# Third adjacency product of pairs one to three: seven block products by the squared matrix, transposed back in the next pair's first product

**Profile.** How to read it: one execution, slowest core, us unless ns; L and a number is a source line. 1 busy time by engine, 2 the same in 40 slices (tenths; PEclk the granted TensorE clock), 3 DMA queues, 4 the chain that set the end, 5 groups by cost and what they waited for, 6 DMA issues and landing times.

```text
span 981.5 us, 14408 instructions
## 1 busy us (share of the span) xinstructions
PE 966.2 (98%) x5279; PEld 846.3 (86%) x5279; DVE 650.9 (66%) x1442; ACT 429.9 (44%) x788; POOL 35.2 (4%) x34
## 2 busy tenths in 40 slices
PE   9999999999999999999999999999999999999994
PEld 7888998889888898888988898898988889898894
DVE  7765557454575545754766656877776786877987
ACT  6353403433044331352434445455454555455765
POOL 0000200002000020000000001001010000100000
PEclk9999999999999999999999999999999999999998
DMA  8000000101011010104600000000000000000001
GB/s 306 1 1 1 13 32 18 69 1 44 0 43 43 0 43 1 61 26 143 232 2 0 1 1 1 0 2 22 1 1 22 0 22 0 22 1 22 1 1 65
DMA packets 11287, 31.01 MB, mean 32 GB/s; under 512 B 1120, under 2 KB 2400, under 8 KB 11232
## 3 DMA queue, kind: packets, MB, share of 16 engines
q1 hardware_dynamic: 11232, 30.30, 8.4%
HBM read 22.95 MB, written 7.34 MB: 31 GB/s over the span
## 4 chain that ended last, share of the span: by engine, by line
PE 95%; DVE 3%; ACT 1%; issue 1%; DVEq 0%; ACTq 0%
PE ps L1192 24%; PE ps L848 19%; PE ps L824 11%; PE ps L826 11%; PE ps L825 11%; PE ps L1030 9%; PE ps L1245 3%; PE ps L1265 2%; PE ps L866 2%; PE ps L1113 1%; PE ps L1022 1%; PE ps L1307 1%; DVE stats L1689 1%; PE ps L1339 1%; PE ps L1308 0%
## 5 line engine op out<-in xcount | busy, mean ns | idle before, releaser
L848 PE MATMUL ps<-adj,t 128*128 128x512 f32 x480 | 112.9, 390 | 0.0
L848 PEld LDWEIGHTS ps<-adj,t 128*128 128x128 f32 x480 | 89.3, 188 | 18.0
L1030 PE MATMUL ps<-s,adj 128*128 128x256 f32 x768 | 94.1, 284 | 0.0
L1030 PEld LDWEIGHTS ps<-s,adj 128*128 128x128 f32 x768 | 92.6, 192 | 0.0
L824 PE MATMUL ps<-adj,node 128*128 128x512 f32 x216 | 84.5, 391 | 0.1
L826 PE MATMUL ps<-adj,node 128*128 128x512 f32 x216 | 84.3, 390 | 0.0
L825 PE MATMUL ps<-adj,node 128*128 128x512 f32 x216 | 84.3, 390 | 0.0
L1610 ACT ACTIVATE gates_x<-ps,lb 128x258 f32<-128x258 f32 (+1 forms) x156 | 66.5, 508 | 40.3 <-PE ps L1192 40.2
L1610 ACT ACTIVATE gates<-ps,lb 128x512 f32<-128x512 f32 (+2 forms) x117 | 66.7, 647 | 37.9 <-PE ps L1192 28.7
L848 PE MATMUL ps<-sx,t 128*128 128x512 f32 x360 | 83.2, 389 | 0.0
L848 PEld LDWEIGHTS ps<-sx,t 128*128 128x128 f32 x360 | 67.6, 188 | 14.0
(11 more groups left out here) (250 smaller groups left out, 1819.2 us busy)
## 6 DMA issues: line engine op xcount, KB each, us to landing
xb<-in_x SPq DMA_DIRECT2D x7, 1024.0 KB, 4.9
sx_raw<-in_adj_t SPq DMA_DIRECT2D x8, 512.0 KB, 8.6
adj_raw<-in_adj_t SPq DMA_DIRECT2D x8, 512.0 KB, 7.8
out<-xb SPq DMA_DIRECT2D x7, 512.0 KB, 2.6
xn<-xb SPq DMA_DIRECT2D x3, 1024.0 KB, 4.0
xb<-xn SPq DMA_DIRECT2D x6, 512.0 KB, 6.9
xb<-in_x SPq DMA_DIRECT2D x2, 512.0 KB, 5.4
lw_raw<-in_wih_t SPq DMA_DIRECT2D x1, 1024.0 KB, 11.3
```

The costliest lines, as they stand in the source:

```text
L848: last = pe.matmul(dst, t7[:, B_BLOCK[v], a, tile], A_BLOCK[v](b, t), start=start and t == 0 and (a, b) == (HI, HI), stop=t == QUARTER - 1 ...
L1030: last = pe.matmul(dst, adj[:, a, m, nt:nt + P], s3[:, b, m, :, :].rearrange("p j c -> p (j c)"), start=(m == 0 and t == 0 and (a, b) == ( ...
```

**Old kernel.**

- time, median of three (lowest to highest): 983.54 us (983.18 to 983.77)
- profiled execution: its own time, its span: 983.22 us, 981.5 us
- granted TensorE clock, mean: 0.996
- PE busy: 966.2 us (98%), 5279 matmuls
- PEld (weight loads, beside PE): 846.3 us (86%)
- DVE, ACT, POOL busy: 650.9 us (66%), 429.9 us (44%), 35.2 us (4%)
- chain that ended last: PE 95%, DVE 3%
- L1030, `a3`: 768 matmuls of 256 columns: 94.1 us, idle before 0.0
- L848, block products: 840 matmuls of 512 columns: 112.9 and 83.2 us, idle before 0.0

**Reference program.**

```python
def _slconv(x, adj, S, W):                       # S is adj
    support = jnp.einsum('bnf,fh->bnh', x, W)
    weighting = adj * S                          # adj squared, element by element, 1024 x 1024
    return jnp.einsum('nm,bmh->bnh', weighting, support)

h = relu(_slconv(x, adj, adj, W1))               # 128 -> 256 features
h = relu(_slconv(h, adj, adj, W2))               # 256 -> 512
g = _slconv(h, adj, adj, W3)                     # 512 -> 128: the third product by squared adj
x = layernorm(x + g)                             # 8 batch elements of 1024 x 128
# then two plain graph convolutions, four short LSTMs per element and a second layernorm
```

**Change tried.** In pairs one to three (not in the last, which keeps `a3`) the third product is done like the other two. The `W3` output of both elements is turned by the same sixteen transposes (`flip`), in other places; ScalarE writes the blocks, VectorE makes four block sums, seven low parts and the sums of the outputs, and TensorE does seven block products under the name `s`. The outputs then stand transposed in SBUF (`a3_out`); sixteen new transposes (`back`) turn them, two blocks after `P1` and two after `P5` of the next pair's first product, and VectorE adds the four banks onto the rows, ahead of the statistics.

```diff
+        MM_TAIL = (MM_MIDDLE + seven(1)[:3] + ["flip 0 0", "flip 0 1"] + seven(1)[3:] + MM_H2
+                   + ["flip 1 0", "1 s3 1", "s P1", "flip 1 1"] + seven("s")[1:])
...
                 def adjacency(e):
                     lo_done(f"{e} B11")
-                    signals(block_product(bank(f"{e} a"), 1, True), f"{e} P1")
+                    signals(block_product(bank(f"{e} a"), 1, True, e), f"{e} P1")
+                    if e == "s":
+                        flip_half(1, 1)
                     lo_done(f"{e} T1")
...
+                    if e == 1 and not last_pair:
+                        flip_half(0, 0)
+                        flip_half(0, 1)
...
+                def transposed(dst, src):
+                    for t in range(4):
+                        last = pe.transpose(dst[:, t * F:(t + 1) * F], src[:, t * P:(t + 1) * P], ident_f[:])
+                    return last
+
+                def flip_half(e, half):
+                    lo_done(f"{e} s3t {half}")
+                    signals(transposed(bank(f"flip {e} {half}"), s3t[:, e, half * BANK:(half + 1) * BANK]),
+                            f"flip {e} {half}")
+
+                def back_block(name):
+                    signals(transposed(bank(f"back {name}"), c_block("s", name, "raw")), f"back {name}")
...
                     pe.wait_ge(a_lo, reached_before("lo", it, "n T4"))
                     signals(block_product(bank("x a"), 1, True), "x P1")
+                    pe.wait_ge(a_lo, reached_before("lo", it, "s C22 sum"))
+                    back_block("C12")
+                    back_block("C22")
                     signals(block_product(bank("x e"), 5, True), "x P5")
+                    pe.wait_ge(a_hi, reached_before("hi", it, "s C11"))
+                    back_block("C11")
+                    pe.wait_ge(a_lo, reached_before("lo", it, "s C21 sum"))
+                    back_block("C21")
                     signals(block_product(bank("x b"), 6, True), "x P6")
                     signals(block_product(bank("x c"), 3, True), "x P3")
                     lo_done("x r")
                     signals(block_product(bank("x b"), 7, False), "x P7")
...
+                if last_pair:
+                    (turns and a3 as before)
+                else:
+                    flip_half(1, 0)
+                    s3_product(1, 1)
+                    adjacency("s")
...
# ScalarE, end of a pair
+                    flip_raw(1, 0)
+                    block_hi("s", "B11")
+                    sum_hi("s", "T1")
+                    sum_hi("s", "T2")
+                    sum_hi("s", "T3")
+                    flip_raw(1, 1)
+                    part_p1("s")
+                    block_hi("s", "B21")
+                    sum_hi("s", "T4")
...
# VectorE, start of a pair
-                    pair_sums(it - 1, lambda name: reached("lo", it, name), counted)
+                    for name in BACK:                       # C12, C22, C11, C21
+                        e, half = 0 if name[2] == "2" else 1, int(name[1]) - 1
+                        mm_done(f"back {name}")
+                        if name == "C12":
+                            dve.wait_ge(xp_in, it * 32)
+                        counted(f"sum {name}")
+                        rows = xp[:, e, half * QUARTER:(half + 1) * QUARTER, :].rearrange("p t c -> p (t c)")
+                        nc.vector.tensor_tensor(rows, rows, bank(f"back {name}"), ALU.add).then_inc(a_lo, 1)
+                    own_done("sum C21")
                     row_stats(pair_rows(), stats_at(it - 1))
                     q_sum("x")
                     row_aggregates(pair_rows(), stats_at(it - 1))
...
# r_sum("x"), inverse_root, c_sum("x", "C12") and so on, as before
...
# VectorE, end of a pair
+                    t1_sum("s")
+                    block_lo("s", "B11")
+                    s3t_copy(1, 1)
+                    t2_sum("s")
+                    block_lo("s", "T1")
+                    t3_sum("s")
+                    block_lo("s", "B22")
+                    t4_sum("s")
+                    block_lo("s", "T2")
+                    block_lo("s", "T3")
+                    block_lo("s", "B21")
+                    q_sum("s")
+                    block_lo("s", "T4")
                     dve.wait_ge(xp_in, it * 32 + 16)
                     mm_done("1 s3 1")
                     x_lo_of("B11")
+                    r_sum("s")
                     x_lo_of("B22")
                     x_lo_of("B21")
                     for v, name in enumerate(X_DIFFS):
                         dve.wait_ge(x_diff, it * len(X_DIFFS) + (2, 4, 3, 4)[v])
                         block_lo("n", name)
+                    c_sum("s", "C12")
+                    c_sum("s", "C22")
+                    c_sum("s", "C21")
```

More of the change, by code:

```diff
@@ L99, in build @@
         from_a11 = sb("from_a11", [P, 2, BANK], F32, s3t_at)
+        a3_out = sb("a3_out", [P, 4, BANK], F32, s3t_at)
+        S3_AT = {"B22": node_at, "T3": node_at + 4 * KB, "B11": r2_at, "T1": r2_at + 4 * KB, "T2": r2_at + 8 * KB,
+                 "B21": r2_at + 12 * KB, "T4": big_at + 28 * KB}
+        s7 = {v: sb(f"s7_{v}", [P, 2, BANK], F32R, at) for v, at in S3_AT.items()}
+        s7_raw = {v: sb(f"s7_{v}_raw", [P, BANK], F32, at + 4 * BANK) for v, at in S3_AT.items()}
         tile_sum = sb("tile_sum", [P, N], F32, s3t_at + 4 * N)
@@ L240, in w1_names @@
             return [f"{e} w1 {u}" for u in range(u0, u1)]
[L243 to L247, removed]
+        MM_MIDDLE = (h2_names(0, 0, 0, K3) + h2_names(0, 1, 0, 2) + ["0 s3 0"] + h2_names(0, 1, 2, K3)
+                     + w1_names(1, 0, 2) + ["0 s3 1"] + w1_names(1, 2, 4))
+        MM_H2 = h2_names(1, 0, 0, K3) + h2_names(1, 1, 0, 2) + ["1 s3 0"] + h2_names(1, 1, 2, K3)
+        MM_TAIL = (MM_MIDDLE + seven(1)[:3] + ["flip 0 0", "flip 0 1"] + seven(1)[3:] + MM_H2
+                   + ["flip 1 0", "1 s3 1", "s P1", "flip 1 1"] + seven("s")[1:])
+        MM_TAIL_LAST = (MM_MIDDLE + seven(1) + MM_H2
+                        + ["turn 0 0", "turn 1 0", "1 s3 1", "turn 0 1", "turn 1 1", "a3 first"]
+                        + [f"a3 {u}" for u in range(A3)])
         PLAIN = ["0 C11", "0 C12", "0 C21", "0 C22"]
         MM_FIRST = ["x0 0", "x0 1", "x1 0", "x1 1"] + w1_names(0, 0, 4) + PLAIN + MM_TAIL
-        MM_NEXT = (["x P1", "x P5", "x P6", "x P3", "x P7", "x P2"] + w1_names(0, 0, 2) + ["x P4"]
-                   + w1_names(0, 2, 4) + seven(0) + MM_TAIL)
+        MM_START = (["x P1", "back C12", "back C22", "x P5", "back C11", "back C21", "x P6", "x P3", "x P7", "x P2"] + w1_names(0, 0, 2) + ["x P4"]
+                    + w1_names(0, 2, 4) + seven(0))
+        MM_NEXT, MM_LAST = MM_START + MM_TAIL, MM_START + MM_TAIL_LAST
         def c_names(e, *names):
@@ L261, in build @@
         X_H1 = ["x C12", "x C22", "0 h1 0", "0 h1 1", "x C11", "x C21", "0 h1 2", "0 h1 3", "w2 w3", "S1"] + PLAIN
-        HI_ONE = (["1 raw 0", "1 raw 1", "1 B11", "1 T1", "1 raw 2", "1 raw 3", "1 T2", "1 B22", "1 p1", "1 T4",
-                   "1 T3", "1 B21"] + hi_second(1, *C_ORDER) + ["s3 0 0", "s3 1 0", "s3 0 1", "s3 1 1"])
-        HI_X = ["n B11", "n B22", "n B21", "n T1", "n T2", "n T3", "n T4"]
+        HI_H1 = ["1 raw 0", "1 raw 1", "1 B11", "1 T1", "1 raw 2", "1 raw 3", "1 T2", "1 B22", "1 p1", "1 T4",
+                 "1 T3", "1 B21"]
         FROM_A11 = ["from a11 0", "from a11 1"]
-        HI_TAIL = HI_ONE + HI_X + FROM_A11
+        HI_TAIL = (HI_H1 + ["s raw 0 0", "s raw 0 1", "s B22"] + hi_second(1, *C_ORDER)
+                   + ["s raw 1 0", "s B11", "s T1", "s T2", "s T3", "s raw 1 1", "s p1", "s B21", "s T4", "n B11",
+                      "n B22", "n B21", "n T1", "n T2", "n T3", "n T4", "s C11"])
         HI_FIRST = (PRE + X_H1 + ["S2"] + h2_names(0, 0, 0, K3) + ["S3"] + h2_names(0, 1, 0, 2) + ["S4"]
@@ L272, in build @@
         HI_NEXT = HI_START + hi_second(0, *C_ORDER) + HI_TAIL
-        HI_LAST = HI_START + hi_second(0, *C_ORDER) + HI_ONE + ["n x"] + FROM_A11
+        HI_LAST = (HI_START + hi_second(0, *C_ORDER) + HI_H1 + hi_second(1, *C_ORDER)
+                   + ["s3 0 0", "s3 1 0", "s3 0 1", "s3 1 1", "n x"] + FROM_A11)
         LO_C = ("C12 sum", "C12", "C22 sum", "C22", "C11", "C21 sum", "C21")
@@ L282, in build @@
         LO_ONE = (["1 T1 sum", "1 B11", "0 s3t 1", "1 T2 sum", "1 T1", "1 T4 sum", "1 T2", "1 T3 sum", "1 B22", "1 q",
-                   "1 T3", "1 B21", "1 T4", "1 r"] + lo_second(1, *LO_C) + ["s3 0 0", "s3 1 0", "1 s3t 1", "s3 0 1", "s3 1 1"])
-        LO_X = ["n B11", "n B22", "n B21", "n T1", "n T2", "n T3", "n T4"]
+                   "1 T3", "1 B21", "1 T4", "1 r"] + lo_second(1, *LO_C))
         X_DIFFS = ("T1", "T2", "T3", "T4")
-        LO_TAIL = LO_ONE + LO_X
+        LO_TAIL = LO_ONE + ["s T1 sum", "s B11", "1 s3t 1", "s T2 sum", "s T1", "s T3 sum", "s B22", "s T4 sum", "s T2",
+                            "s T3", "s B21", "s q", "s T4", "n B11", "s r", "n B22", "n B21", "n T1", "n T2", "n T3",
```

(151 more changed lines are left out.)

**Predicted.** TensorE was taken to bound the stretch. From 983.5 us, 7.6 us of TensorE time saved over three pairs came off and 4.5 us of new waits for `r` were added: 980.4 us, range 977.0 to 983.5 us.

**Effect.** Change in run time: +0.61%.

The changed kernel takes 989.33 us (989.1 to 989.58) against 983.39 us before it (medians of four runs each): 1.0061 times as long, 95% interval 1.0048 to 1.0073. The forecast was 980.4 us. The profiled execution took 989.35 us, with a span of 987.4 us, at a mean granted clock of 0.995; before the change it was 0.996.

A forecast was written before the change was run, and what follows sets the result against it.

The forecast's parts named there:

- TensorE bounds the stretch, and a shorter product shortens it: End of a pair into the next: TensorE matmuls follow without idle time, so TensorE time removed, less new VectorE waits, counts.
- the gain: Per pair on TensorE: 23.19 us of `a3` removed, 19.25 us of block products and 1.40 us of turns added; net 2.54 us.
- the sum had 1.40: Next pair's first product: four blocks turned back on TensorE at 0.35 us each, 1.40 us added a pair.
- The seventh product of the next pair waits for the sum `r` behind the statistics: Next pair's first product: `P7` waits for `r` behind the statistics on VectorE, some 1.5 us a pair, 4.5 us in all.
- The forecast's own two times: Next pair's first product: `r` ready at about 13.8 us, TensorE reaching `P7` at 12.4 us.
- The blocks of the new product come just in time: `s` product: no wait for its blocks; VectorE has about 22 operations of 0.65 us in 22 us.
- the way to a slower kernel: `s` product: late chains for `P1`, `P5`, `P6`, some 2 us a pair, about 986.5 us; slower by over 0.2% given 0.12.

**Why the prediction was wrong.**

The kernel became 5.9 us slower, 989.3 against 983.4 us, where 980.4 us had been forecast. The main cause: four of VectorE's block sums and low parts for the new product ran at the same time as four subtractions on GpSimd and took 1.27 to 1.78 us each instead of 0.69; that made the second and third block product of the new product start 0.76 and 1.88 us late, in each of three pairs, 7.9 us in all. With the subtractions moved from GpSimd to VectorE alone the kernel took 982.2 us, and with them left on GpSimd but begun after the fourth block product (and two output sums taken earlier) 981.0 us.

Point by point:

- *TensorE bounds the stretch, and a shorter product shortens it.* This held. But the gain was put at 2.54 us a pair, and about 2.1 came. In the kernel whose subtractions began later, a middle pair took 119.56 us from first product to first product (249.70 to 369.26), 1.23 of them the wait for `r`; that leaves 118.33, where the kernel before took 120.43 (134.41 to 254.84). Part of what is missing is the new transposes: two groups of eight took 0.79 us each and the product behind the first group 2.85 us instead of 2.72, together over 1.7 us where the sum had 1.40. The rest is not split up.
- *The seventh product of the next pair waits for the sum `r` behind the statistics, 1.5 us a pair.* This held, at 1.23 us: `r` ended 13.77 us after the start of that product (255.52 to 269.29), where 13.8 was forecast, and TensorE without the wait would have come to `P7` after 12.6 instead of 12.4. (The forecast's own two times differ by 1.4, not 1.5.) But moving `r` alone did not win the time back. With `q` and `r` taken ahead of the statistics the kernel still took 988.8 us: VectorE stood idle 1.3 us ahead of them, and the `W1` products then waited up to 1.0 us for `C12`. With the subtractions on VectorE and the aggregates and the inverse root, 2.9 us of work, put off behind `C12` and `C22`, the wait was gone, and the kernel took 978.6 us instead of the 982.2 with the subtractions moved alone.
- *The blocks of the new product come just in time, with VectorE at about 0.65 us an operation.* This is the step that failed. The chain is just in time when an operation takes 0.69 us: without GpSimd beside it neither product waits. But at this place in the kernel before, VectorE's operations beside GpSimd took 0.69 us with one operand in PSUM, and those with both operands in SBUF ran, but for their first 0.2 us, while GpSimd was idle. GpSimd starts its subtractions when the last `W3` product is done, which is also when these sums begin, and nothing in the sum asked what a VectorE operation costs then: the wait for these blocks stood at nothing, and it was 2.64 us a pair. The forecast even named the way to a slower kernel (late chains, some 2 us a pair, 986.5 us) without looking for what would make it happen.

The Trainium skill, "SBUF — State Buffer", section "Who interferes with whom", states that a VectorE instruction with two SBUF inputs contends with a GpSimd instruction that reads SBUF, because its second input comes through the read interface the two engines share, and that one with at most one SBUF input, outside the two-port modes, does not. The trace agrees on both: beside a running GpSimd subtraction a copy from PSUM took 0.69 us, an operation on two SBUF tiles up to 1.78 us, and the subtraction itself 1.74 instead of 1.29 us. In the back-to-back stretch each engine then started one operation every 1.70 us (VectorE at 235.32, 237.01, 238.71 and 240.41, GpSimd at 236.50 and 238.20).

From one first product to the next the first middle pair went from 120.43 to 122.24 us, 1.81 us longer. It holds 3.87 us of late starts (0.76, 1.88 and 1.23); without them it would be 2.06 us shorter than before, which agrees with the 2.1 us above. Over the whole kernel, the changed one is 1.13 us ahead at the second pair's first product (133.28 against 134.41), then loses 1.81 and 1.86 us in the two middle pairs. The last pair has the turning back and the wait for `r` but not the shorter product, and loses 3.02 us (377.80 to 473.74 against 375.26 to 468.18, from its first product to the transposes ahead of its `a3`). That makes 5.6 us of the 5.9; the rest was not traced further.

**What to carry to other kernels.**

When work moves beside another engine's work, take its duration from a place where the neighbour is busy in the same way, above all for VectorE operations with both inputs in SBUF beside GpSimd; a row from a quiet place, or one with an operand in PSUM, says nothing about it. Before reordering a queue to release one waiter, add up the whole queue behind the last input, and ask when each result's own inputs arrive: taking one result earlier can move the wait to the next one, the more so where the engine then stands idle for an input. Work that nobody waits for is what can leave the stretch.

**What the runs showed of the hardware that had not been expected.**

A 128 x 512 sum or low part of two SBUF tiles on VectorE went from 0.68 to as much as 1.78 us beside GpSimd subtractions, which themselves went from 1.29 to 1.74 us: four such subtractions (5.2 us alone, 6.4 us here) delayed VectorE by about 3.9 us a pair (its four slow operations took 6.29 us from start to start, 234.12 to 240.41, against 4 x 0.60). Eight 32-bit transposes of 128 x 128 between matmuls took 0.79 us, four 0.35 us, and a block product behind eight of them 2.85 us instead of 2.72.
